# Eight-layer chain on one core: reciprocal roots of the layer norms moved to ScalarE (logarithm and exponential, one Newton step on VectorE)

## The chip, the cores and the metric

One core of one Trainium2 chip runs the whole program. The metric is device microseconds of one execution, given as the median of several. Five engines work side by side, each with its own instruction queue in program order: TensorE (PE), VectorE (DVE), ScalarE (ACT), GpSimd (POOL) and SyncE (SP, which here only issues DMAs). They hand work to each other through semaphores.

## The reference, cut to what matters

The residual stream x holds 4 x 256 = 1024 tokens of 256 features. Eight layers follow each other, and each one reads a layer norm of x and adds its result to x:

```
def _layernorm(x, axis=-1, eps=1e-05):
    m = jnp.mean(x, axis=axis, keepdims=True)
    v = jnp.var(x, axis=axis, keepdims=True)
    return (x - m) / jnp.sqrt(v + eps)
...
    x = x + _L0_xattn_ref(ctx_1024, _layernorm(x, axis=-1), ...)   # mamba
    x = x + _L0_ffn_ref(_layernorm(x, axis=-1), ...)               # ffn0
    x = x + _L1_xattn_ref(_layernorm(x, axis=-1), ctx_1024, ...)   # attn1
    x = x + _L1_ffn_ref(_layernorm(x, axis=-1), ...)               # ffn1
    x = x + _L2_xattn_ref(_layernorm(x, axis=-1), ctx_1024, ...)   # attn2
    x = x + _L2_ffn_ref(_layernorm(x, axis=-1), ...)               # attn3, then moe3
    x = x + _L3_xattn_ref(_layernorm(x, axis=-1), ctx_1024, ...)   # attn4
    x = x + _L3_ffn_ref(_layernorm(x, axis=-1), ...)               # ffn5
```

The names behind the # are those of the kernel's functions. The layer norm of the first line enters mamba only as a gate and is part of mamba's own code. The sixth line holds two more norms, RMS norms with a gain: one is joined with the layer norm (attn3), the other stands before its experts (moe3). So there are eight boundaries at which the reciprocal roots of 1024 tokens are taken: mamba to ffn0, ffn0 to attn1, attn1 to ffn1, ffn1 to attn2, attn2 to attn3, attn3 to moe3, moe3 to attn4, attn4 to ffn5.

## The kernel before, in words

x lies in SBUF as `g.X`, 128 partitions x 8 tiles x 256 features; tile i holds tokens 128 i to 128 i + 127. A norm makes `g.XN` (normalised rows) and then `g.XT`, its transpose, in four pieces of 128x512: pieces k = 0, 1 belong to tokens 0 to 511 (half 0), k = 2, 3 to tokens 512 to 1023 (half 1). The order of every engine's work is written out by hand: each layer gives one function per engine, and program() strings them together, so that an engine meets the instructions of a norm exactly where its queue has them.

`norm_halves` (L213) is the norm at most boundaries. VectorE: `measure` adds the last results of the layer before to x (`adds`), takes statistics of each tile (L251, bn_stats) and joins them (L254, bn_aggr); `root` (L257) takes the reciprocal root of the four tiles' variances, by `rsqrt_two` (L192): an addition of eps and eight steps that begin at a bit trick, and one more for minus mean times root (L269). Each of these ten instructions waits for the one before through a semaphore (`g.dve_steps`). VectorE does half 0, half 1, and then normalises tiles 4 and 5 (L240). ScalarE (L308) waits for half 0's root, normalises tiles 0 to 3 (L241, or L238 with the gain of moe3), copies the transposed pieces 0 and 1 out of PSUM (L317, or L319 with gain), waits for half 1's root, normalises tiles 6 and 7 and copies piece 2. TensorE (L294) transposes half 0 (L304) once ScalarE has done tiles 0 to 3, does the next layer's first work on half 0 (`between`), and then transposes half 1.

At ffn0 to attn1 the first half is `early`: ffn0 measures half 0 and takes its root within its own loop. At mamba to ffn0 the older `norm` (L325) does all eight tiles in one go, after the four additions at L839. attn3 has its own form (L2183, L2189, L2312): two roots per token in one go, rows of the norm split between ScalarE and VectorE. The norm of ffn1 (L1726) is a third form, and neither it nor mamba's own is touched; the change has to do with the seven other boundaries.

ScalarE's functions come in table sets, and a load (ACT_TABLE_LOAD) stands before an activation whose function the loaded set lacks. Before the change there are five such loads, all in mamba and ffn0.

Of the kernel before, what the change touches and what calls it, by code (L numbers as in the profile page):

```python
# [20 lines left out]
P = 128  # L21
B, S, D, C = 4, 256, 256, 128
TOK = B * S
# [110 lines left out]
def setup(g):  # L134
# [16 lines left out]
    def gpsimd(pool):  # L151
# [6 lines left out]

        pool.memset(g.before, 0.0).then_inc(s["before"], 1)
# [53 lines left out]
def norm_halves(g, src=None, dst=None, rms=False, gain=None, gain_in=None, banks=(0, 1, 2, 3), between=None, early=False, meanwhile=None):  # L213

# [10 lines left out]
    rstd0, own0, tail0, g_tr = g.n_rstd, g.n_own, g.n_tail, g.n_xt  # L225
    g.n_norm += 1
    g.n_rstd += 2
    g.n_own += 2
    g.n_tail += 6
    g.n_xt += 1  # L230
    g.xt_done = 2 * g.n_xt
    xt_at = lambda k: g.XT[:, k % 2, (k // 2) * HALF:(k // 2 + 1) * HALF]

# [9 lines left out]
    def measure(dve, h):  # L243
        per = len(adds) // 2
        for k in range(h * per, h * per + per):
# [9 lines left out]
        g.dve_steps(ins)  # L255

    def root(dve, h):  # L257
        step = g.dve_steps
        of = slice(4 * h, 4 * h + 4)
        mean, var = g.mv[:, of, 0], g.mv[:, of, 1]  # L260
        if rms:
            step(dve.tensor_tensor(g.t8a[:, of], mean, mean, ALU.mult))
            step(dve.tensor_tensor(g.var[:, of], var, g.t8a[:, of], ALU.add))
        ins = rsqrt_two(dve, step, g.rstd[:, of], g.var[:, of], g.t8a[:, of], g.t8b[:, of], 1e-5, g.var[:, of] if rms else var)
        if rms:
            ins.then_inc(s["norm_rstd"], 1)
        else:
            step(ins)
            dve.scalar_tensor_tensor(g.t8b[:, of], mean, -1.0, g.rstd[:, of], ALU.mult, ALU.mult).then_inc(s["norm_rstd"], 1)  # L269

    if early:
        g.first_half = dict(measure=lambda dve: measure(dve, 0), root=lambda dve: root(dve, 0))

    def vector(dve):
        for h in range(int(early), 2):
            measure(dve, h)
            root(dve, h)
        if rms:
            dve.wait_ge(s["norm_rstd"], rstd0 + 2)
# [14 lines left out]
        dve.wait_ge(s["norm_ready"], own0 + 2)  # L294
        dve.wait_ge(s["norm_tail"], tail0 + 6)

    def tensor(pe):
        for k in range(4):
            kt, h = k % 2, k // 2
            pe.wait_ge(s["norm_tail"], tail0 + (4, 6)[h])  # L300
            if h:
                pe.wait_ge(s["norm_ready"], own0 + 2)
# [3 lines left out]
            if k == 1:  # L306
                between(pe)

    def scalar(act):
        for h in range(2):  # L310
# [3460 lines left out]
```

## Time and profile before

| | |
|---|---|
| median of 3 runs | 1445.02 us (1442.9 to 1446.18) |
| the profiled execution, its own time | 1444.38 us |
| its span | 1442.7 us |
| TensorE busy | 1308.5 us (91%) |
| VectorE busy | 1019.7 us (71%) |
| ScalarE busy | 706.2 us (49%) |
| granted TensorE clock, mean | 0.948 |

The span is the time between the first and the last instruction of the profiled execution; the run's own time has 1.7 us around it. Busy time is a share over all layers, so it says little about one boundary; there the timeline and the chain of waits are read. In the timeline a row gives start, duration, engine, line, operation, what is written and read, how many were merged, and in brackets how long the engine had been idle and what ended that.

### The profile page before, as it was taken

The numbers are of one execution on the slowest core, as the hardware profiler recorded it, in microseconds if no ns is written. First come the engines' busy times: TensorE is split into PE (matmuls) and PEld (weight loads), VectorE is DVE, ScalarE is ACT, GpSimd is POOL, SyncE is SP. The second block draws the span as 40 slices with busy tenths as digits, with TensorE's granted clock in tenths as the row PEclk, the third lists the DMA queues.
The fourth block names the chain that finished last, engine by engine and source line by source line (L and its number), as shares of the span: only waits on it lengthen the run. The fifth ranks groups of instructions, "written<-read, shape, count | busy, mean of one in ns | idle before, by whom it ended". The sixth has DMA issues, their size and how long they took to land.

```text
span 1442.7 us, 20922 instructions
## 1 busy us (share of the span) xinstructions
PE 1308.5 (91%) x6697; PEld 921.1 (64%) x6697; DVE 1019.7 (71%) x2266; ACT 706.2 (49%) x1824; POOL 270.2 (19%) x256
## 2 busy tenths in 40 slices
PE   7799699989996668999999789987999999989997
PEld 4455465663342355766776789976888888765554
DVE  7999877988986877778777522236666666667664
ACT  5787424444774847455554112225666666623110
POOL 0677310010000003222220371111111111201000
PEclk9799889999998879999999699998999999989999
DMA  6589500034502000010105488855222221101330
GB/s 215 174 272 304 201 3 0 0 74 76 82 17 85 0 0 1 1 37 1 37 1 146 167 309 310 306 190 194 74 73 73 75 75 68 36 1 48 88 85 29
DMA packets 83572, 141.80 MB, mean 98 GB/s; under 512 B 45606, under 2 KB 57327, under 8 KB 78529
## 3 DMA queue, kind: packets, MB, share of 16 engines
q1 hardware_dynamic: 80528, 134.44, 29.4%
q0 software_dynamic: 1872, 4.22, 0.8%
q10 hardware_dynamic: 1088, 2.10, 0.4%
q8 instruction: 44, 0.72, 0.2%
q14 instruction: 40, 0.32, 0.1%
HBM read 105.32 MB, written 26.37 MB: 91 GB/s over the span
## 4 chain that ended last, share of the span: by engine, by line
PE 75%; DVE 13%; ACT 4%; issue 3%; DMA 2%; POOL 1%; SPq 1%; DVEq 0%; POOLq 0%; ACTq 0%
PE psum L3330 5%; PE psum L2507 5%; PE psum L2073 4%; PE psum L2827 4%; PE psum L963 4%; PE psum L2879 4%; PE psum L2857 4%; PE psum L2115 4%; PE psum L2892 3%; PE psum L600 3%; PE psum L3340 3%; PE psum L534 3%; PE psum L2518 2%; DVE roomB L1629 2%; PE psum L2105 2%
## 5 line engine op out<-in xcount | busy, mean ns | idle before, releaser
L2949 ACT ACTIVATE roomA<-psum,roomA 128x256 f32<-128x256 f32 x128 | 70.9, 559 | 87.2 <-DVE roomA L3016 86.8
L2170 ACT ACTIVATE roomA<-psum,roomA 128x128 f32<-128x128 f32 (+1 forms) x128 | 53.3, 427 | 84.3 <-DVE roomA L2245 84.1
L1629 DVE TENSOR_REDUCE roomB<-psum 128x2 f32<-128x512 f32 x128 | 81.4, 686 | 10.6 <-PE psum L1468 10.1
L2678 DVE SCALAR_TENSOR_TENSOR roomA<-roomA,psum 128x512 f32<-128x512 f32 x23 | 15.9, 690 | 102.3 <-ACT roomA L2567 102.2
L2036 POOL TENSOR_TENSOR roomA<-roomA 128x512 f32<-128x512 f32 x40 | 50.9, 1274 | 176.9 <-DVE roomA L2238 176.9
L879 POOL TENSOR_TENSOR roomA<-roomA 128x1024 f32<-128x1024 f32 (+1 forms) x32 | 74.6, 2332 | 26.7 <-DVE roomA L800 26.7
L2073 PE MATMUL psum<-own,roomB 128*128 128x512 f32 x160 | 75.0, 594 | 3.4 <-DVE roomA L2237 2.1
L3330 PE MATMUL psum<-roomA,roomB 128*112 128x512 f32 (+1 forms) x168 | 74.8, 593 | 0.3 <-DVE roomA L3558 0.3
L800 DVE TENSOR_TENSOR_SCAN roomA<-roomA,psum 128x512 f32<-128x512 f32 x64 | 74.4, 1204 | 0.3 <-ACT roomA L687 0.3
L2879 PE MATMUL psum<-roomA 128*128 128x256 f32 x256 | 67.6, 386 | 1.8 <-ACT roomA L2957 0.8
L2857 PE MATMUL psum<-roomA 128*128 128x256 f32 x256 | 65.6, 379 | 1.7 <-ACT roomA L2949 1.7
L963 PE MATMUL psum<-own,roomB 128*128 128x512 f32 x144 | 67.0, 610 | 0.0
L3438 ACT ACTIVATE roomA<-psum 48x512 f32<-48x512 f32 (+1 forms) x32 | 19.0, 594 | 97.8 <-PE psum L3330 97.8
L600 PE MATMUL psum<-roomA,own 128*128 128x512 f32 x128 | 62.6, 614 | 2.9 <-POOL roomA L879 2.9
L2827 PE MATMUL psum<-roomB,own 128*128 128x256 f32 x256 | 62.6, 389 | 1.6 <-DVE own L288 0.8
L534 PE MATMUL psum<-roomB,own 128*128 128x256 f32 x224 | 60.0, 398 | 1.2 <-DMA own<-x_dram 1.0
L3028 DVE COPY roomA<-psum 128x256 f32<-128x256 f32 x64 | 27.1, 423 | 46.6 <-PE psum L2879 46.1
L2115 PE MATMUL psum<-roomB,roomA 128*128 128x256 f32 x256 | 58.7, 379 | 0.8 <-DVE roomA L2262 0.8
L534 PEld LDWEIGHTS psum<-roomB,own 128*128 128x128 f32 x224 | 43.5, 198 | 24.1 <-issue 7.7
L2892 PE MATMUL psum<-roomB,roomA 128*128 128x256 f32 x256 | 58.0, 378 | 0.0
L2827 PEld LDWEIGHTS psum<-roomB,own 128*128 128x128 f32 x256 | 49.8, 196 | 9.6 <-issue 1.1
L2579 ACT COPY roomA<-psum 128x256 f32<-128x256 f32 x23 | 8.6, 374 | 95.1 <-PE psum L2518 95.1
(523 smaller groups left out, 3368.6 us busy)
## 6 DMA issues: line engine op xcount, KB each, us to landing
roomB<-m_w_dram SPq DMA_DIRECT2D x12, 1536.0 KB
roomA<-m_w_dram SPq DMA_DIRECT2D x11, 1536.0 KB, 8.7
roomA<-m_c_rows SPq DMA_DIRECT2D x32, 512.0 KB, 4.4
a_kv_ready<-roomB SPq DMA_DIRECT2D x28, 512.0 KB, 5.1
roomA<-a_kv_ready SPq DMA_DIRECT2D x8, 1024.0 KB, 4.8
roomA<-a_kv_ready SPq DMA_DIRECT2D x16, 512.0 KB, 4.2
roomB<-a_w_dram SPq DMA_DIRECT2D x4, 1280.0 KB, 5.7
roomB<-f_w_dram SPq DMA_DIRECT2D x8, 624.0 KB, 4.1
```

Source lines behind the costliest of these rows:

```text
L534: ins = pe.matmul(g.ps[:, at * HALF + i * 2 * P:at * HALF + (i + 1) * 2 * P], g.CT[:, t * P:(t + 1) * P], w_kv[:, place_of[r] // 2 * 2 + k ...
L600: pe.matmul(g.bank(Y_BANK + half), g.ident, hC[:, k % 2, half * HALF:(half + 1) * HALF], start=(k % NS == 0), stop=(k % NS == NS - 1), ski ...
L879: pool.tensor_tensor(hC[:, k % 2, whole], h[:, k % 2, whole], c_row[:, k % 3, whole], ALU.mult).then_inc(s["m_hc"], 1)
L963: ins = pe.matmul(g.bank(4 + 2 * (k % 2) + w), w_up[:, kt, e, w * HID:(w + 1) * HID], g.XT[:, kt, half * HALF:(half + 1) * HALF], start=(k ...
L1629: dve.tensor_reduce(maxneg[:, hp // 8, :, m, hp % 8], g.bank(m).rearrange("p (q k) -> p q k", k=S), AX.X, ALU.max, negate=True).then_inc(s ...
L2073: ins = pe.matmul(bank, w, g.XT[:, kt, half * HALF:(half + 1) * HALF], start=(kt == 0), stop=(kt == KD - 1))
L2115: ins = pe.matmul(g.bank(OUT)[:, r * D:(r + 1) * D], OT[:, n % 2, h, r * P:(r + 1) * P], wo[:, h, :], start=(h == 0), stop=(h == HQ - 1))
L2827: ins = pe.matmul(g.bank(bank)[:, i * 2 * P:(i + 1) * 2 * P], g.XT[:, kt, (2 * j + i) * P:(2 * j + i + 1) * P], w_q[:, kt, :], start=(kt = ...
L2857: ins = pe.matmul(g.bank(2 + n % 2)[:, qt * S:(qt + 1) * S], qT[:, q, i * P:(i + 1) * P], kT[:, q, b * S:(b + 1) * S], start=True, stop=True)
L2879: ins = pe.matmul(g.bank(5, S), V[:, q, (2 * b + kt) * P:(2 * b + kt + 1) * P], PT[:, n % 2, kt, :], start=(kt == 0), stop=(kt == 1))
L2892: ins = pe.matmul(g.bank(OB[k])[:, r * D:(r + 1) * D], OT[:, q, i * P:(i + 1) * P], w_o[:, q, :], start=(q == 0), stop=(q == 1))
L3330: ins = pe.matmul(g.bank(bank, rows=m), w[:, kt, at:at + m], xg[:, n % 2, kt, half * HALF:(half + 1) * HALF], start=(kt == 0), stop=(kt == ...
```

## The change

Each root of `norm_halves` and of attn3's norm is taken in three stages. VectorE measures a half and raises `norm_ready`. ScalarE then runs two small activations, Ln (with eps as bias) and Exp with scale -0.5, each waiting for the one before by a semaphore. VectorE `refine`s: three instructions of one Newton step, and minus mean times root. VectorE calls `refine` of half 0 inside the measurement of half 1, behind the wait for half 1's first addition to x. ScalarE has the root of half 1 in its queue behind the normalisation of tiles 0 to 3 and ahead of the copies of pieces 0 and 1. The first half of attn1 stays as it was (`early_root`), and moe3's and attn3's forms follow the same scheme. mamba to ffn0 now uses `norm_halves`; its four additions are handed to it one by one. Five explicit loads of table sets are added: three at the start of ScalarE's part of the norms of ffn0, attn1 and attn4 (a set with Ln and Exp) and two behind the norms of moe3 and ffn5 (the set with Exp and Tanh).

```diff
+LN_EXP, EXP_TANH = "natural_log_exp_and_others", "exp_and_others"
...
     def measure(dve, h):
...
             dve.wait_ge(sem, count)
+            if h == 1 and k == per and by_act[0]:
+                refine(dve, 0)
             for i in range(k * NT // len(adds), (k + 1) * NT // len(adds)):
                 ins = dve.bn_stats(out=g.stats[:, i, :], in_=src[:, i, :])
         g.dve_steps(ins)
         for i in range(4 * h, 4 * h + 4):
             ins = dve.bn_aggr(out=g.mv[:, i, :], in_=g.stats[:, i, :])
-        g.dve_steps(ins)
...
+        if rms:
+            g.dve_steps(ins)
+            mean, var = g.mv[:, of(h), 0], g.mv[:, of(h), 1]
+            g.dve_steps(dve.tensor_tensor(g.t8a[:, of(h)], mean, mean, ALU.mult))
+            ins = dve.scalar_tensor_tensor(g.var[:, of(h)], var, 1e-5, g.t8a[:, of(h)], ALU.add, ALU.add)
+        if by_act[h]:
+            ins.then_inc(s["norm_ready"], 1)
+            if not rms:
+                dve.wait_ge(s["norm_ready"], measured[h])
+                g.dve_steps(dve.tensor_scalar(g.var[:, of(h)], g.mv[:, of(h), 1], 1e-5, None, ALU.add))
+        else:
+            g.dve_steps(ins)
+
+    def refine(dve, h):
         step = g.dve_steps
+        y, v, t1, t2 = (a[:, of(h)] for a in (g.rstd, g.var, g.t8a, g.t8b))
+        dve.wait_ge(s["norm_rstd"], exp_done[h])
+        step(dve.tensor_tensor(t1, y, y, ALU.mult))
+        step(dve.scalar_tensor_tensor(t2, t1, -0.5, v, ALU.mult, ALU.mult))
+        ins = dve.scalar_tensor_tensor(y, t2, 1.5, y, ALU.add, ALU.mult)
+        if not rms:
+            step(ins)
+            ins = dve.scalar_tensor_tensor(t2, g.mv[:, of(h), 0], -1.0, y, ALU.mult, ALU.mult)
+        ins.then_inc(s["norm_rstd"], 1)
...
+    def root(act, h):
+        act.wait_ge(s["norm_ready"], measured[h])
         if rms:
+            ins = act.activation(g.t8a[:, of(h)], g.var[:, of(h)], ACT.Ln)
         else:
+            ins = act.activation(g.t8a[:, of(h)], g.mv[:, of(h), 1], ACT.Ln, bias=g.eps)
+        ins.then_inc(s["norm_tail"], 1)
+        act.wait_ge(s["norm_tail"], ln_done[h])
+        act.activation(g.rstd[:, of(h)], g.t8a[:, of(h)], ACT.Exp, scale=-0.5).then_inc(s["norm_rstd"], 1)
...
     def scalar(act):
+        if load:
+            act.preload_act_table_set(LN_EXP)
+        if by_act[0]:
+            root(act, 0)
         for h in range(2):
-            act.wait_ge(s["norm_rstd"], rstd0 + h + 1)
+            act.wait_ge(s["norm_rstd"], root_done[h])
             for i in ((0, 1, 2, 3), (6, 7))[h]:
                 apply(act, i).then_inc(s["norm_tail"], 1)
+            if h == 0:
+                root(act, 1)
             for k in ((0, 1), (2,))[h]:
                 act.wait_ge(s["xt_psum"], 4 * g_tr + k + 1)
...
 def ffn0(g):
-    head = norm(g)
+    head = norm_halves(g, load=True)
...
 def attn3(g):
         act.wait_ge(s["a3_small"], 48)
+        root(0)
         for half in range(2):
-            act.wait_ge(s["norm_rstd"], rstd0 + half + 1)
+            act.wait_ge(s["norm_rstd"], rstd0 + 2 * half + 2)
             for i in (2, 3):
                 rows(4 * half + i)
             if half == 0:
+                root(1)
                 columns(0)
...
     def measure_rows(dve, half):
         for k in range(2 * half, 2 * half + 2):
             dve.wait_ge(*adds[k](dve))
+            if k == 2:
+                refine_rows(dve, 0)
             for i in range(2 * k, 2 * k + 2):
                 ins = dve.bn_stats(out=g.stats[:, i, :], in_=g.X[:, i, :])
+            if k == 2:
+                rows_of_half(dve, 0)
...
 def moe3(g):
     def scalar(act):
+        act.preload_act_table_set(EXP_TANH)
```

## Rows read from the trace of the kernel before

**Rows 1.** Page, chain that ended last: shares of the span by engine.
```profile
PE 75%; DVE 13%; ACT 4%; issue 3%; DMA 2%; POOL 1%; SPq 1%; DVEq 0%; POOLq 0%; ACTq 0%
```
**Rows 2.** Timeline, moe3 to attn4: start, us, engine, line, what, [idle before].
```profile
975.64 0.17 DVE L195 TENSOR_SCALAR own<-own 128x4 f32<-128x4 f32 x1
...
977.42 0.16 DVE L269 SCALAR_TENSOR_TENSOR own<-own 128x4 f32<-128x4 f32 x1
977.50 0.48 DVE L2687 SCALAR_TENSOR_TENSOR own<-roomA,own 128x256 f32<-128x256 f32 x1
977.62 2.07 ACT L241 ACTIVATE own<-own 128x256 f32<-128x256 f32 x4 [7.77 <-DVE own L269]
...
982.48 5.85 PE L2827 MATMUL psum<-roomB,own 128*128 128x256 f32 x16 [0.77 <-ACT own L317]
...
983.21 0.38 DVE L254 BATCH_NORM_AGGREGATE own<-own 128x2 f32<-128x6 f32 x4
```
**Rows 3.** Timeline, ffn1 to attn2.
```profile
515.64 0.59 ACT L1851 COPY roomA<-psum 128x512 f32<-128x512 f32 x1 [0.27 <-PE psum L1813]
...
516.24 0.74 DVE L1902 SCALAR_TENSOR_TENSOR own<-psum,roomA,own 128x512 f32<-128x512 f32 x1
516.35 2.07 ACT L241 ACTIVATE own<-own 128x256 f32<-128x256 f32 x4
...
519.24 0.38 DVE L254 BATCH_NORM_AGGREGATE own<-own 128x2 f32<-128x6 f32 x4
...
520.55 3.75 PE L1925 MATMUL psum<-roomA,own 128*128 128x256 f32 x8 [0.77 <-ACT own L317]
```
**Rows 4.** Timeline, ffn0 to attn1.
```profile
292.63 0.63 ACT L1036 ACTIVATE roomA<-roomA 128x512 f32<-128x512 f32 x1
...
297.23 1.07 ACT L317 COPY own<-psum 128x512 f32<-128x512 f32 x2 [2.01 <-PE psum L304]
...
298.44 1.97 PE L1425 MATMUL psum<-roomB,own 128*128 128x256 f32 x8 [0.82 <-ACT own L317]
299.49 0.38 DVE L254 BATCH_NORM_AGGREGATE own<-own 128x2 f32<-128x6 f32 x4
...
303.03 1.09 PE L304 MATMUL psum<-own 128*128 128x128 f32 x8 [2.62 <-ACT own L241]
```
**Rows 5.** Timeline, mamba to ffn0.
```profile
165.91 2.47 DVE L839 TENSOR_TENSOR own<-own,psum 128x512 f32<-128x512 f32 x4
...
174.03 1.58 ACT L403 ACTIVATE own<-own 128x256 f32<-128x256 f32 x3 [14.26 <-DVE own L362]
...
179.90 6.97 PE L972 MATMUL psum<-roomB,own 128*128 128x8 f32 x32 [0.87 <-DVE own L377]
```
**Rows 6.** Timeline, attn2 to attn3.
```profile
535.37 3.67 PE L2073 MATMUL psum<-own,roomB 128*128 128x512 f32 x8 [0.97 <-ACT own L2189]
...
539.05 0.59 ACT L2162 ACTIVATE roomA<-psum 64x512 f32<-64x512 f32 x1
```
**Rows 7.** Timeline, attn4 to ffn5.
```profile
1280.80 0.38 DVE L254 BATCH_NORM_AGGREGATE own<-own 128x2 f32<-128x6 f32 x4
1280.93 0.59 ACT L317 COPY own<-psum 128x512 f32<-128x512 f32 x1 [0.93 <-PE psum L304]
```
**Rows 8.** Groups by line, ScalarE: count, busy us, mean ns, idle before.
```profile
L677 ACT ACT_TABLE_LOAD x1 | 1.3, 1283 | 0.0
L687 ACT ACT_TABLE_LOAD x1 | 1.3, 1283 | 0.0
...
L2550 ACT ACTIVATE roomA<-roomA 128x64 f32<-128x64 f32 x1 | 0.3, 256 | 8.3 <-DVE roomA L2619 8.3
L649 ACT ACTIVATE roomA<-roomB 128x32 f32<-128x32 f32 x1 | 0.2, 229 | 4.7 <-DMA roomB<-m_dt_dram 4.7
```
**Rows 9.** Busy time by stretch: us, PE, PEld, DVE, ACT, POOL, granted clock, DMA.
```profile
519.50:525.50 6.00, 5.23 (x17) 4.16 (x16) 2.40 (x14) 2.25 (x5) 0.00 (x0) 0.50 0.00 0
...
304.50:307.00 2.50, 2.50 (x7) 1.94 (x6) 2.43 (x9) 0.41 (x1) 0.00 (x0) 0.50 0.94 175
```

More of the change, by code:

```diff
@@ L157, in gpsimd @@
         pool.tensor_copy(g.identb, g.ident).then_inc(s["ident"], 1)
+        pool.memset(g.eps, 1e-5)
         pool.memset(g.before, 0.0).then_inc(s["before"], 1)
@@ L225, in norm_halves @@
     rstd0, own0, tail0, g_tr = g.n_rstd, g.n_own, g.n_tail, g.n_xt
+    by_act = (int(not early), 1)
+    measured = (own0 + by_act[0], own0 + sum(by_act))
+    ln_done = (tail0 + by_act[0], tail0 + by_act[0] + 4 + 1)
+    exp_done = (rstd0 + 1, rstd0 + by_act[0] + 2)
+    root_done = (rstd0 + by_act[0] + 1, rstd0 + by_act[0] + 3)
+    tails = (tail0 + by_act[0] + 4, tail0 + sum(by_act) + 6)
+    owned = own0 + sum(by_act) + 2
     g.n_norm += 1
-    g.n_rstd += 2
-    g.n_own += 2
-    g.n_tail += 6
+    g.n_rstd = root_done[1]
+    g.n_own = owned
+    g.n_tail = tails[1]
     g.n_xt += 1
@@ L276, in vector @@
             measure(dve, h)
-            root(dve, h)
-        if rms:
-            dve.wait_ge(s["norm_rstd"], rstd0 + 2)
+        refine(dve, 1)
+        dve.wait_ge(s["norm_rstd"], root_done[1])
         for i in (4, 5):
@@ L835, in vector, with add_back @@
         dve.wait_ge(s["m_k_squared"], 32)
-        for b in range(4):
-            dve.wait_ge(s["m_back"], b + 1)
-            xs = g.X[:, 2 * b:2 * b + 2, :].rearrange("p i d -> p (i d)")
-            dve.tensor_tensor(xs, xs, g.bank(4 + b), ALU.add).then_inc(s["layer_done"], 1)
+    def add_back(dve, b):
+        dve.wait_ge(s["m_back"], b + 1)
+        xs = g.X[:, 2 * b:2 * b + 2, :].rearrange("p i d -> p (i d)")
+        dve.tensor_tensor(xs, xs, g.bank(4 + b), ALU.add).then_inc(s["layer_done"], 1)
+        return s["layer_done"], base + b + 1
     def gpsimd(pool):
@@ L885, in gpsimd @@
                 open_gate(4 + k - 18)
+    base = g.done_count
+    g.last_adds = [lambda dve, b=b: add_back(dve, b) for b in range(4)]
+    g.last_done = lambda dve, sem, count: None
     g.done_count += 4
@@ L1681, in attn1 @@
     base = g.done_count
-    head = norm_halves(g, banks=(4, 5, 2, 3), between=lambda pe: [queries(pe, i) for i in range(2)], early=True)
+    head = norm_halves(g, banks=(4, 5, 2, 3), between=lambda pe: [queries(pe, i) for i in range(2)], early=True, load=True)
     xt_done = g.xt_done
@@ L2195, in residual, with root @@
                .then_inc(s["norm_tail"], 1)
+        def root(half):
+            act.wait_ge(s["norm_ready"], own0 + 3 * half + 1)
+            act.activation(flat_half(ta, half), flat_half(nv, half), ACT.Ln).then_inc(s["norm_tail"], 1)
+            act.wait_ge(s["norm_tail"], tail0 + 3 * half + 1)
+            act.activation(flat_half(nr, half), flat_half(ta, half), ACT.Exp, scale=-0.5).then_inc(s["norm_rstd"], 1)
         act.wait_ge(s["a3_small"], 48)
+        root(0)
         for half in range(2):
-            act.wait_ge(s["norm_rstd"], rstd0 + half + 1)
+            act.wait_ge(s["norm_rstd"], rstd0 + 2 * half + 2)
             for i in (2, 3):
@@ L3074, in attn4 @@
     g.done_count += 1
-    head = norm_halves(g, banks=(2, 3, 4, 5), between=lambda pe: first_jobs(pe))
+    head = norm_halves(g, banks=(2, 3, 4, 5), between=lambda pe: first_jobs(pe), load=True)
     xt_done = g.xt_done
@@ L3628, in program @@
         g.var, g.rstd, g.t8a, g.t8b = (own.take(NT) for _ in range(4))
+        g.eps = own.take(1)
         g.roomA = sb("roomA", 25600)
```

157 lines of the change are left out of this document (38 added, 119 removed).

## The prediction

> **What bounds the kernel now.** I read the page's chain of waits first, by engine: three quarters of the span hang on TensorE, an eighth on VectorE [rows 1]. What a boundary costs is then read in the timeline, in the few microseconds in which TensorE waits for a norm. At each of them the same picture stands: VectorE runs its ten root instructions one behind the other, ScalarE starts tiles 0 to 3 right behind the last, then come the transposes, ScalarE's copies of pieces 0 and 1, and 0.14 us behind the second copy TensorE's next work [rows 2, 3]. The ten take 977.58 - 975.64 = 1.94 us, about 0.2 each, of which 0.17 is the instruction [rows 2]. That is the most that one root can give back. Half 1 mostly hides: TensorE is still at `between` when it is ready. So the first question at every boundary is when piece 1 of half 0 is copied.
>
> **The new root by itself.** Two small activations replace six of VectorE's ten steps. The nearest rows are 0.23 us (32 columns) and 0.26 us (64 columns) [rows 8]; four columns with a bias read per partition I set at 0.30 for Ln and 0.25 for Exp, with hand-overs 0.65 us together. From above, one of 256 columns takes 0.52 [rows 2], so the pair lies between 0.5 and 1.15. VectorE keeps four dependent steps in `refine`, 0.77, and adds eps beside ScalarE. With both engines free a root takes 0.65 + 0.77 = 1.42 instead of 1.94: 0.5 gained. Three things in the order of the queues take that back: `refine` of half 0 stands behind the next addition to x; root 0 stands behind whatever ScalarE has still to do for the layer before; and root 1, which needs all of half 1 measured, stands in ScalarE's queue ahead of the copies of half 0. Behind it wait piece 0, piece 1, TensorE's `between` and half 1's transposes.
>
> **moe3 to attn4.** Measurement ends at 975.62. VectorE adds eps (0.2), does the two instructions of tile 4's addition (0.48 each and a hand-over, 1.0) and then `refine` (0.77): ScalarE starts tile 0 at 977.65, no earlier than the 977.62 of before [rows 2]. From the addition's start to the end of half 1's measurement was 983.59 - 977.50 = 6.1 us; the addition now precedes the root, so 5.05 us are left behind `refine`: it ends at 982.7. Root 1 ends at 983.3, two copies (0.59 each, as in [rows 7]) at 984.5, `between` starts at 984.6 instead of 982.48: **+2.1**. Those 16 matmuls set the end there (TensorE goes from them straight to half 1's transposes), and the half clock they begin in may last longer, for which I add 0.3.
>
> **ffn1 to attn2.** ScalarE's last copies for ffn1 run until 516.23 [rows 3], while the half is measured at 514.34 (ten steps before 516.32). Root 0 so ends at 516.75, VectorE waiting; `refine` ends at 517.53 and tile 0 starts at 517.57 instead of 516.35, 1.2 later. From there half 1 needs 519.62 - 516.98 = 2.6 us (the 0.74 of its first addition is done), ending at 520.15; root 1 ends at 520.8, copies at 522.0, `between` at 522.1 instead of 520.55: +1.55. Its eight matmuls ran at a granted clock of 0.50 [rows 9], the lower level of 1.2 GHz, and a later start puts more of the stretch behind them at 2.4 GHz, which gives 0.25 back: **+1.3**.
>
> **ffn0 to attn1.** Half 0 keeps its old root. The table load (1.28 [rows 8]) starts when ScalarE's last activation of ffn0 ends, at 293.26; tiles 0 to 3 end at 296.6, 1.3 later than before, and TensorE, which had other work until then, loses 0.1. But root 1 needs half 1 measured, at 299.87 [rows 4]; it ends at 300.5, the copies (1.07) at 301.5 instead of 298.3, and the queries of tiles 0 and 1 run from 301.65 to 303.6. They had filled a wait. Now half 1's transposes follow them at 303.6 instead of 303.03: **+0.6**. Without the block half 1 would have gained the 0.5 of the root.
>
> **mamba to ffn0.** The one norm becomes two halves. Additions and statistics take turns at 1.4 us per pair of tiles, as at the other boundaries; half 0 is measured at 169.2, `refine`d at 170.9, half 1 at 173.5; root 1 ends at 174.1 and `refine` at 174.9; ScalarE does tiles 6 and 7 at 175.6 after two copies, the last copy lands at 179.2 and the logits start at 179.35 instead of 179.90 [rows 5]: **-0.5**. The table load lies in ScalarE's 14.26 us of idle time there. SP's weight loads, which wait for the last addition, start some 4 us later; they feed ffn0's loop and attn1, tens of microseconds on.
>
> **attn2 to attn3.** The same block moves `columns(0)` and with it TensorE's first projection from 535.37 to 537.1, 1.7 later. Yet the first drain of a projection started at 539.05, when ScalarE had done half 1's rows, not when its four matmuls (half of 3.67) were over [rows 6]. They now end at 538.95, and half 1's rows at 538.1. The second projection is late by 0.5. I take **+0.2**, between -0.9 (the rotation, no longer disturbed, starts sooner) and +1.9 (the projection falls into a half clock).
>
> **attn3 to moe3, attn4 to ffn5.** In the second the measurement of half 1 ended at 1281.18 and the first copy started at 1280.93 [rows 7]: VectorE's saving brings root 1's end to 1281.0, level with the copy. `refine` behind one addition of 0.7 gains 0.2 of 1.94. I take **-0.1** there and **+0.1** at moe3, which repeats it without eps; 0.3 either way each. The two loads behind these norms lie in idle time: ScalarE had 8.3 us before moe3's first Exp [rows 8].
>
> **Sum.** -0.5 + 0.6 + 1.3 + 0.2 + 0.1 + 2.4 - 0.1 = +4.0 us. The profiled execution took 1444.38 (span 1442.7 and 1.7 around it), 0.64 below the median; +4.0 makes it 1448.4, and the median 1445.02 becomes 1449.0. Each 0.1 us of root moves six blocked places by 0.1, so the bounds of the pair give -0.9 to +3.0.
>
> **Table loads, row against rule.** In mamba an Ln got a load of 1.28 us, and the Exp behind it another [rows 8]: two loads for a pair. The Trainium skill ("ScalarE: Activation LUTs", section on table sets) says that Ln and Exp share one set, so that the pair needs one load. By the rule the thirteen roots on ScalarE add no load beyond the five named ones; the row shows that this depends on which set is asked for. That gives rival 4.
>
> **Rivals.**
> 1. *Only the root's length counts, faster.* The place is every boundary, the price 0.5 x 7 = 3.5 us: 1441.5. It decides if ScalarE is free for each root and half 1 is measured before piece 0 is transposed. For it: VectorE's root lies before the start of ScalarE's tiles everywhere. Against: [rows 3, 4] show ScalarE busy and half 1 measured after the copies. 0.15.
> 2. *The half clock is met less often, no change.* At attn2 the stretch from 519.5 to 525.5 ran at 0.50 with TensorE busy for 5.23 us [rows 9]. So did 2.5 us behind attn1's transposes. If all of that falls at 2.4 GHz, half of it comes back: 4.0 - 2.6 - 1.25, and the time is 1445.2. Against: waits before these matmuls become longer, not shorter. 0.12.
> 3. *The half clock is met more often, slower still.* TensorE's waits at attn1 and attn3 grow from 0.8 to 3.9 and from 1.0 to 2.8 us. If attn1's queries (1.97) and transposes (1.09) double [rows 4], 3.1 come on top: 1452.1; attn3's first projection (1.84) as well would make it 1453.9. 0.20.
> 4. *Ln and Exp each load their table.* 13 x 2 x 1.28 = 33 us, nearly all exposed: 1482. 0.03.
>
> **Numbers.** My forecast has 0.50, with its own range 1446.5 to 1451.5. A measurement of this kernel tells 0.2%, 2.9 us, from no change, so slower begins at 1447.9. Faster is rival 1, 0.15. Within 0.2% are rival 2 and the low side of mine, 0.12 + 0.13. Slower is the rest, 0.37 + 0.20 + 0.03 = 0.60. The range 1441.8 to 1454.0 takes in rivals 1 (in part), 2 and 3 and leaves about 0.15 out.
>
> **What would show it.** Right: at attn4 ScalarE's copies of pieces 0 and 1 directly behind an Exp, and `between` 2 us later against the end of moe3's additions; at attn2 VectorE idle before its Newton step until ScalarE's copies end; at attn1 the queries behind the measurement of half 1; ten loads of tables, none at a root. Wrong: copies before root 1; ScalarE's pair over 1.15 us; attn4's `between` no later. It fails as a whole if the later starts are caught up behind the boundaries, where some other wait ends last.

## The result, and the profile after

The changed kernel takes 1452.13 us (median of 13 runs, 1446.16 to 1456.09), the kernel before 1445.11 (13 runs, 1439.78 to 1449.40, interleaved with them). The ratio is 1.0041, with a 95% interval of 1.0027 to 1.0056: 3.9 to 8.1 us slower. The forecast was 1449.0, slower, with 1441.8 to 1454.0 as the range. The sign came out. The size was too small, +4.0 against +5.9 by the ratio and +7.0 by the medians, and some terms that make up that sum were wrong in opposite directions.

Each execution has its mean granted clock on record, and by it those of the changed kernel fall into two groups. Five took 1446.2 to 1449.1 us at a clock of 0.941 to 0.944; eight took 1451.1 to 1456.1 at 0.933 to 0.939. Their means are 2.3 and 8.9 us above the 1444.75 of the kernel before. Of the kernel before, 84 executions taken with the experiments have their clock on record: 83 show 0.941 or more, one 0.939. So the greater part of the loss, 4.1 of the 6.4 us between the means, lies in executions that meet a lower clock, and the forecast of +4.0 falls between the groups: only one of the 13 executions is within 2 us of 1449.0.

The chain of waits (page, shares by engine) hardly moves against [rows 1]; a loss of 0.4% can't be found there.

```profile
PE 76%; DVE 13%; ACT 5%; issue 3%; DMA 2%; POOL 1%; SPq 0%; DVEq 0%; POOLq 0%; ACTq 0%
```

So I compared TensorE's matmuls, which stand in the same order in all kernels here: the start of a matmul in a trace, counted from the trace's first matmul, minus the same for the kernel before. The table gives what this difference gained since the row above, stretch by stretch. "Again" is a second profile of the changed kernel; the other columns are experiments below. Two of them have all their roots on VectorE, as before: "halves" changes mamba to ffn0 alone, "wait" moe3 to attn4 alone.

```
from the row above to ...            changed   again   copies first   combined   halves    wait
ffn0's first logits                    -1.89   -1.62          -1.55      -0.35    -0.40   +0.61
attn1's first bf16 product (L1413)     +0.15   +0.28          -0.95      -2.63    -0.32   -1.84
attn1's last matmul (L1462)            +5.64   +1.21          +1.36       0.00    +0.18   +0.44
ffn1's last group (L1750)              +0.84   +1.45          +1.26      +1.25    +1.78   +1.16
attn2's first sums                     +1.24   +1.24          +1.25      +0.66    +0.67   +0.66
attn3's first projection               +1.09   +1.32          -0.42      +0.31    +0.07   -0.01
attn3's first output product           +0.17   -1.17          -1.03      -0.93     0.00    0.00
moe3's last matmul                     -2.00   -0.50          -2.91      -2.59    -0.32   -0.20
attn4's first queries                  +1.79   +1.82          +0.04      -0.57    -0.01   +4.40
attn4's first output product           +1.96   +1.98          +0.33      +0.14    +0.34   -0.29
ffn5's first logits                    -0.47   -0.61          -0.97      -1.23    -0.27   +0.35
end                                     0.00   -0.01          +3.30      +3.31    +1.05   +0.20
sum                                    +8.52   +5.39          -0.29      -2.63    +2.76   +5.47
```

The first row is no price of the change: steps of -0.3 to -1.7 us arise within the first 10 us of mamba in all six columns, and of that the change touches nothing but one small memset on GpSimd. The last two columns show how far a row can move where nothing was changed: +1.2 and +1.8 at ffn1's last group, +0.7 at attn2's first sums. The rows to explain are those that repeat in both profiles of the changed kernel and go beyond that: attn1's body (1.2 at least), attn2 (+1.24), attn3's first projection (+1.1, +1.3), attn4 (+1.8 and +2.0).

Timeline of the changed kernel, moe3 to attn4, for [rows 2] (start, us, engine, line, what, idle before):

```profile
980.66 0.30 ACT L299 ACTIVATE own<-own 128x4 f32<-128x4 f32 x1 [3.85 <-DVE own L262]
980.86 0.48 DVE L2657 SCALAR_TENSOR_TENSOR own<-roomA,own 128x256 f32<-128x256 f32 x1
980.99 0.21 ACT L302 ACTIVATE own<-own 128x4 f32<-128x4 f32 x1
...
981.90 0.16 DVE L280 TENSOR_TENSOR own<-own 128x4 f32<-128x4 f32 x1
...
982.69 2.07 ACT L247 ACTIVATE own<-own 128x256 f32<-128x256 f32 x4 [1.49 <-DVE own L285]
...
984.82 1.97 PE L336 MATMUL psum<-own 128*128 128x128 f32 x8 [11.00 <-ACT own L247]
...
987.65 0.30 ACT L299 ACTIVATE own<-own 128x4 f32<-128x4 f32 x1 [2.88 <-DVE own L262]
987.98 0.20 ACT L302 ACTIVATE own<-own 128x4 f32<-128x4 f32 x1
988.09 1.06 ACT L355 COPY own<-psum 128x512 f32<-128x512 f32 x2
...
989.29 6.68 PE L2797 MATMUL psum<-roomB,own 128*128 128x256 f32 x16 [2.50 <-ACT own L355]
```

Both halves of the forecast stand here. The new root is ready at 981.2, and VectorE starts the Newton step at 981.90, behind the addition of 980.86; tile 0 starts 2.03 us behind the first step after the measurement (980.66), against 977.62 - 975.64 = 1.98 before. And the copies (L355) follow directly behind the Exp of half 1, 1.3 us after the transposes ended (984.82 + 1.97 = 986.79). From the end of half 0's measurement to attn4's first matmuls it is 989.29 - 980.66 = 8.63 us, before it was 982.48 - 975.64 = 6.84.

Changed kernel, ffn0 to attn1, for [rows 4]:

```profile
298.41 1.05 ACT L355 COPY own<-psum 128x512 f32<-128x512 f32 x2
...
299.61 3.36 PE L1370 MATMUL psum<-roomB,own 128*128 128x256 f32 x8 [3.75 <-ACT own L355]
...
302.81 1.04 PE L336 MATMUL psum<-own 128*128 128x128 f32 x8
```

The copies follow half 1's Exp (298.30 to 298.51), and the queries, behind them, take 3.36 us instead of 1.97, at a granted clock of 0.58 between 299.6 and 303.0. From ffn0's last matmul to half 1's transposes the boundary takes 1.71 us more than before, and 1.75 in the second profile. The kernel before runs the 3.4 us from 304.2 at 0.50, the changed one at 1.00, and that gives 1.7 back before the first bf16 product: the table's +0.15 and +0.28 are the balance.

Changed kernel, ffn1 to attn2, for [rows 3]:

```profile
518.11 2.00 ACT L1796 COPY roomA<-psum 128x512 f32<-128x512 f32 x4
518.47 0.38 DVE L262 BATCH_NORM_AGGREGATE own<-own 128x2 f32<-128x6 f32 x4
...
520.01 0.30 ACT L299 ACTIVATE own<-own 128x4 f32<-128x4 f32 x1
520.35 0.21 ACT L302 ACTIVATE own<-own 128x4 f32<-128x4 f32 x1
520.65 0.16 DVE L280 TENSOR_TENSOR own<-own 128x4 f32<-128x4 f32 x1 [0.82 <-ACT own L302]
...
521.44 2.07 ACT L247 ACTIVATE own<-own 128x256 f32<-128x256 f32 x4 [0.89 <-DVE own L285]
...
523.57 1.97 PE L336 MATMUL psum<-own 128*128 128x128 f32 x8 [4.65 <-ACT own L247]
...
526.30 3.75 PE L1870 MATMUL psum<-roomA,own 128*128 128x256 f32 x8 [0.77 <-ACT own L355]
```

The Ln stands idle-free behind ScalarE's last copy for ffn1, 1.16 us after the half was measured, and VectorE waits 0.82 us for it. So tile 0 starts 2.59 us behind the measurement (521.44 - 518.85), against 2.01 before (516.35 - 514.34): 0.58 of the row's 1.24. The other 0.66 is the clock that half 0's transposes met. They took 1.97 us here, and before:

```profile
518.48 1.30 PE L304 MATMUL psum<-own 128*128 128x128 f32 x8 [2.88 <-ACT own L241]
```

In "halves" and "wait", whose roots here are VectorE's, the transposes took 1.97 too, and the row is +0.67 and +0.66.

Changed kernel, attn2 to attn3, for [rows 6]:

```profile
540.75 0.21 ACT L2146 ACTIVATE roomA<-roomA 128x8 f32<-128x8 f32 x1
540.87 1.25 ACT L2134 ACTIVATE own<-psum,roomB 128x512 f32<-128x512 f32 x2
...
542.21 8.36 PE L2018 MATMUL psum<-own,roomB 128*128 128x512 f32 x12 [2.66 <-issue]
...
546.00 0.59 ACT L2107 ACTIVATE roomA<-psum 64x512 f32<-64x512 f32 x1 [2.91 <-PE psum L2018]
```

The columns again follow the Exp. But the projection's first matmuls, 0.46 us each before (3.67 for eight), take 0.85 now, and the drain waits 2.91 us for them.

The granted clock of such stretches (windows: us, PE, PEld, DVE, ACT, POOL, clock, DMA), for [rows 9]:

```profile
343.50:356.50 13.00, 13.00 (x93) 4.17 (x94) 7.78 (x15) 6.10 (x8) 0.00 (x0) 0.50 0.12 23
542.00:548.00 6.00, 5.79 (x7) 2.52 (x8) 1.08 (x4) 2.27 (x5) 0.00 (x0) 0.50 0.00 0
978.50:995.00 16.50, 7.68 (x22) 6.14 (x23) 9.96 (x36) 5.13 (x12) 0.34 (x3) 0.50 0.65 229
1005.50:1008.50 3.00, 2.71 (x13) 2.71 (x14) 0.00 (x0) 2.76 (x5) 2.92 (x2) 0.51 0.83 318
```

All four are at 1.2 GHz. The kernel before has none in attn1's body and none at attn3's start, and at attn4 one of 13.7 us, where the changed kernel has one of 17.1 and another of 3.4.

ScalarE's groups (count; busy us, mean ns), for [rows 8]:

```profile
L343 ACT ACT_TABLE_LOAD x3 | 3.8, 1283 | 0.7 <-ACT roomA L2556 0.7
L299 ACT ACTIVATE own<-own 128x4 f32<-128x4 f32 x9 | 2.7, 298 | 26.4 <-DVE own L262 26.4
L302 ACT ACTIVATE own<-own 128x4 f32<-128x4 f32 x11 | 2.3, 206 | 0.3
```

Ln 0.30, Exp 0.21, and ten loads in all, none at a root: the pair was priced well (0.50 to the end of Exp, 0.6 to VectorE).

### The profile page after: what moved, and what is told of

Read it like the earlier page. It is cut to its first block, busy times and chain, and to the rows that moved or that the text cites. A ratio compares the mean times of both kernels' runs of the same rounds, so it can differ in the third digit from the quotient of the medians.

```text
span 1450.4 us, 20909 instructions
## 1 busy us (share of the span) xinstructions
PE 1316.7 (91%) x6697; PEld 922.5 (64%) x6697; DVE 1009.0 (70%) x2205; ACT 720.5 (50%) x1859; POOL 269.9 (19%) x257
## 4 chain that ended last, share of the span: by engine, by line
PE 76%; DVE 13%; ACT 5%; issue 3%; DMA 2%; POOL 1%; SPq 0%; DVEq 0%; POOLq 0%; ACTq 0%
PE psum L2476 5%; PE psum L3300 5%; PE psum L2018 5%; PE psum L908 4%; PE psum L2849 4%; PE psum L2797 4%; PE psum L2827 4%; PE psum L2060 4%; PE psum L2862 3%; PE psum L540 3%; PE psum L3310 3%; PE psum L474 3%; PE psum L2487 3%; PE psum L2050 2%; DVE roomB L1574 2%
## 5 line engine op out<-in xcount | busy, mean ns | idle before, releaser
L1574 DVE TENSOR_REDUCE roomB<-psum 128x2 f32<-128x512 f32 x128 | 81.6, 686 | 13.7 <-PE psum L1413 13.3
L2018 PE MATMUL psum<-own,roomB 128*128 128x512 f32 x160 | 78.1, 615 | 3.6 <-issue 2.7
L908 PE MATMUL psum<-own,roomB 128*128 128x512 f32 x144 | 67.2, 612 | 0.0
```

The costliest lines, as they stand in the source:

```text
L908: ins = pe.matmul(g.bank(4 + 2 * (k % 2) + w), w_up[:, kt, e, w * HID:(w + 1) * HID], g.XT[:, kt, half * HALF:(half + 1) * HALF], start=(k ...
L1574: dve.tensor_reduce(maxneg[:, hp // 8, :, m, hp % 8], g.bank(m).rearrange("p (q k) -> p q k", k=S), AX.X, ALU.max, negate=True).then_inc(s ...
L2018: ins = pe.matmul(bank, w, g.XT[:, kt, half * HALF:(half + 1) * HALF], start=(kt == 0), stop=(kt == KD - 1))
```

## The experiments

Two theories. The first is the prediction's: the order of ScalarE's queue makes the loss, root 1 ahead of the copies of half 0 above all. The second is its rival: what counts is where TensorE meets the half clock, above all the new stretch in attn1's body, and that falls by chance. Times are medians, ratios are to the kernel before on the same chip.

**Copies first, everywhere.**

```diff
         for h in range(2):
...
-            if h == 0:
-                root(act, 1)
             for k in ((0, 1), (2,))[h]:
...
+            if h == 0:
+                root(act, 1)
...
             if half == 0:
-                root(1)
                 columns(0)
+                root(1)
```

> The changed kernel with ScalarE's root of half 1 moved behind the copies of pieces 0 and 1, in norm_halves and in attn3; all else as changed. Theory 1 (the place of root 1 in ScalarE's queue is what costs): at attn4 the copies start with the end of half 0's transposes (986.79 in the changed kernel's trace) instead of behind the Exp (988.09), so the first work on half 0 comes 1.3 us sooner; at attn3 the columns start at about 539.6 instead of 540.87, 1.3 sooner; at attn1 the queries fill a wait again, 0 to 0.5; at attn2 nothing, since there the copies already follow the transposes. Sum -2.6 to -4.5 us, 1447.5 to 1449.5, ratio to before 1.0015 to 1.003. Theory 2 (the half clock costs: a stretch of 13.7 us at a granted clock of 0.50 in attn1's body, from 343 us on, which the kernel before lacks and which put 5.6 us on the span): the time follows that stretch and not the order of the queue: 1451 to 1453 with the stretch in the trace, 1445 to 1447 without it.

1446.18 us, ratio 1.0010 (0.9998 to 1.0021), where the changed kernel had 1.0041 and 1.0052. Some 4.5 to 6 us come back for moving each boundary's pair of activations, a little more than expected. Three of the 12 executions have a clock of 0.940 or less, where eight of 13 had it. In the table attn3's and attn4's rows return to about zero or below. It still isn't faster than before, for two reasons. Some 16 us behind ffn5's first logits a new stretch of 6.8 us at 0.50 costs 3.3; the two other kernels with copies first everywhere, below, lose 3.3 and 2.8 there. And at mamba to ffn0 the move costs: from mamba's last matmul to the first logits, which need both halves, it takes 1.0 us more than before here (0.7 and 0.8 in those two), and 0.4 less in the six traces that have root 1 ahead of the copies and the five loads.

**Each place alone.** The same move at attn4, at attn3, and at attn1 only (an argument of norm_halves, or attn3's two lines).

> The changed kernel with root 1 behind the copies of pieces 0 and 1 at moe3 to attn4 alone. Theory 1 with the clock behind it (a later first block of attn4 also stays longer at a granted clock of 0.50: 17.1 us and 3.4 more in the changed kernel against 13.7 in the kernel before and with all copies first): from the steps between TensorE's first and later matmuls in the run with all copies first, +0.04 and +0.33 against +1.80 and +1.96, 3.4 us less, 1448.7. Delay alone, the clock by chance: 1.3 to 1.8 less, 1450.5. Theory 2 (attn1's stretch is all that counts): no change, 1452.

> The changed kernel with root 1 behind the column copies at attn2 to attn3 alone. With all copies first the step to attn3's first projection was -0.27 instead of +1.42 and the one behind it -1.04 instead of +0.18, so 1.7 to 2.9 us less are expected, 1449.2 to 1450.4, and no stretch at 0.50 at attn3's start (6.8 us in the changed kernel). The prediction's own term for this place was +0.2, so by it hardly anything should come back: 1452.

> The changed kernel with root 1 behind the copies of pieces 0 and 1 at ffn0 to attn1 alone. If the late queries there are what leads to the stretch at 0.50 in attn1's body (13.7 us in the changed kernel, 3.4 in the one with attn2's root on VectorE, none in the three others), the body gives back 1.4 to 5.6 us: 1446.5 to 1450.7, and its trace has no such stretch. If that stretch comes by chance (one transfer of a_shifts that landed after 2.4 instead of 1.4 us), the gain is that of the boundary, 0 to 0.5: 1451.6 to 1452.1. With the runs on attn3 and attn4 alone the three gains should add up to some 6 us, what all together gave.

| place | median us | ratio (95%) | clock 0.940 or less |
|---|---|---|---|
| attn4 | 1447.73 | 1.0024 (1.0007 to 1.0040) | 5 of 12 |
| attn3 | 1448.72 | 1.0031 (1.0013 to 1.0048) | 5 of 12 |
| attn1 | 1447.20 | 1.0015 (1.0000 to 1.0030) | 3 of 12 |

All three ratios lie under the changed kernel's 1.0041, but the intervals overlap with its own, so the times alone price no single place. Together they would be 7.7 us under 1.0041 x 1445, against 4.5 for all at once, which is within what intervals of 2 us either way allow but no proof that the prices add. The traces are sharper. Copies first at attn4 alone (timeline):

```profile
978.33 0.30 ACT L299 ACTIVATE own<-own 128x4 f32<-128x4 f32 x1 [3.89 <-DVE own L262]
...
984.49 0.59 ACT L355 COPY own<-psum 128x512 f32<-128x512 f32 x1 [0.27 <-PE psum L336]
...
985.22 5.69 PE L2799 MATMUL psum<-roomB,own 128*128 128x256 f32 x16 [0.77 <-ACT own L355]
985.32 0.30 ACT L299 ACTIVATE own<-own 128x4 f32<-128x4 f32 x1 [0.24 <-DVE own L262]
```

The measurement's end to the first matmuls takes 985.22 - 978.33 = 6.89 us instead of 8.63, the stretch at 0.50 lasts 13.7 us as before, and attn4's two rows are +0.04 and -0.15 instead of +1.8 and +2.0. In the five traces of kernels that have the block here and their loads in place, the first row lies at +1.77 to +1.88; in five without it, at -0.57 to +0.04. The second row doesn't part the kernels so well: with the block it is +0.3 in the kernel with copies first at attn3 alone, +1.4 to +2.0 in the four others, and +1.6 without the block in the last kernel below. It goes with a second stretch of 3.4 us at 0.50: the five traces at +1.4 to +2.0 have it, and of the others only the kernel without the explicit loads, at +1.5.

Copies first at attn3 alone:

```profile
537.61 3.67 PE L2018 MATMUL psum<-own,roomB 128*128 128x512 f32 x8 [0.96 <-issue]
```

Eight matmuls at full speed again, and no stretch at 0.50 there.

Copies first at attn1 alone:

```profile
297.72 1.07 ACT L355 COPY own<-psum 128x512 f32<-128x512 f32 x2 [0.76 <-PE psum L336]
298.94 1.97 PE L1372 MATMUL psum<-roomB,own 128*128 128x256 f32 x8 [0.82 <-ACT own L355]
...
302.79 1.09 PE L336 MATMUL psum<-own 128*128 128x128 f32 x8 [1.89 <-ACT own L247]
```

The queries fill the wait for half 1 again. From ffn0's last matmul to half 1's transposes the boundary takes 0.56 us less than before, in this and in the three other kernels with copies first here, and 1.7 to 2.1 more in the five with the block and their loads. attn1's body takes 1.45 more all the same.

**The suspected cost alone, in the kernel before.**

```diff
+            if hold and h == 0:
+                act.wait_ge(s["norm_rstd"], rstd0 + 2)
             for k in ((0, 1), (2,))[h]:
```

> The kernel before with one wait added, at moe3 to attn4: ScalarE waits for VectorE's root of half 1 ahead of the copies of pieces 0 and 1. No logarithm, no exponential, no table load. This is the suspected cost alone and larger: half 1 is measured at 983.59 in the trace of before, its ten steps end at 985.5, so the copies end at 986.7 and attn4's first block starts at 986.9 instead of 982.48. Theory 1: +4.4 us, and 0.3 to 2 more where the block then stays longer at 0.50: 1449 to 1451. Rival (the cost lies in ScalarE's roots or in the clock by chance, and a later first block is caught up behind the boundary): within 1 us of before.

```profile
986.37 0.16 DVE L269 SCALAR_TENSOR_TENSOR own<-own 128x4 f32<-128x4 f32 x1
986.56 1.07 ACT L319 COPY own<-psum 128x512 f32<-128x512 f32 x2 [5.91 <-DVE own L269]
...
987.78 5.56 PE L2829 MATMUL psum<-roomB,own 128*128 128x256 f32 x16 [5.11 <-ACT own L319]
```

1448.28 us, ratio 1.0020 (1.0011 to 1.0029). The step at attn4's first queries is +4.40, as worked out, and nothing of it is caught up in the trace (+5.0 at attn4's end, +0.8 ahead of the wait). The ratio says 1.6 to 4.2 us, somewhat less, and the median is under the 1449 to 1451 expected. None of its 11 executions has a clock under 0.946, so this loss is mostly the delay itself. No logarithm is needed for it: a wait in that place is enough.

**attn2's half 0 back on VectorE**, one more argument that calls the old root there.

> The changed kernel with the root of half 0 at attn2 back on VectorE (ten steps); all else as changed. Theory 1: the Ln there started at 520.01, 1.16 us behind the end of the measurement (518.85), because ScalarE was still copying for ffn1; refine ended at 521.41. VectorE's ten steps would end at about 520.8, so tiles 0 to 3 come 0.6 us sooner, and attn2's first sums 0.6 to 1.0 sooner. Expected -0.6 to -1.2 us, 1451 to 1451.5 if nothing else differs. Theory 2 (half clock stretches decide): no change that can be told, 1446 or 1452 according to whether attn1's body holds the stretch at 0.50.

1452.86 us, ratio 1.0052 (1.0037 to 1.0068). The step is +0.75 instead of +1.24, so 0.5 is given back where 0.6 to 1.0 was expected; the time can't show it, and seven of the ten executions have a clock of 0.940 or less. The trace also says why it isn't more: root 1 there now ends after the transposes and holds the copies up.

**The halves from mamba to ffn0 alone, in the kernel before.**

> The kernel before with one part of the change alone: the norm from mamba to ffn0 in halves (all roots on VectorE, no table loads added, the other boundaries as before). The prediction's term for that boundary was -0.5 us with the new root; with the old root (1.94 instead of 1.42 us, in half 0 alone on the path) 0 is expected: 1444.5 to 1446, the first logits at the same distance from mamba's end within 0.5 us. Theory 2 in its strong form (what comes earlier or later there moves attn1's body into a stretch at half clock) expects 1450 here, with the stretch from 343 us on in the trace.

1445.28 us, ratio 1.0007 (0.9989 to 1.0024): no difference, and no long stretch at 0.50 in attn1. Two of the 12 executions took 1451.8 and 1455.3 us, at a clock of 0.939 and 0.937: the low clock can come with the old roots too.

**The changed kernel again.**

> The changed kernel once more, as it is. Its trace had a stretch of 13.7 us at 0.50 in attn1's body, behind a wait of 0.77 us for the first transfer of a_shifts, which landed after 2.4 us. If both come with the change, they are there again and the body takes 5.6 us more than before; if the stretch is a matter of chance, the body takes 1.2 to 1.7 more, as in five other runs where the transfer landed as late but the clock did not fall for long, and the span is 4 us shorter. Ratio to before 1.0027 to 1.0056 again either way.

1452.23 us, ratio 1.0052 (1.0037 to 1.0067). Its profile is the third column of the table: attn2, attn3's start and attn4 as in the first, but no stretch at 0.50 in attn1's body, and the body +1.21 instead of +5.64. So that stretch doesn't come in every execution. But it can't be struck from the change's price either. This profiled execution (1449.02 us, clock 0.941) is one of the two at a higher clock in this run, the first one (1452.13, 0.938) was of the other group; and of the changed kernel's 19 executions 12 have a clock of 0.940 or less, against one of 84 of the kernel before. Of all 13 traces, the two with the lowest clock (0.938, and 0.930 without the explicit loads) hold a stretch of 13.7 us in attn1's body, and none of the eleven others does, at 0.941 and more. Whether the low executions that have no trace hold it too is not shown. What repeats in both profiles is the late transfer. First a_shifts transfers and the wait for them, changed kernel again, then kernel before (SPq rows: issue on SP's queue):

```profile
335.58 0.35 SPq L1330 DMA_DIRECT2D a_shifts<-roomB  x1
338.00 0.56 SPq L1334 DMA_DIRECT2D roomA<-a_shifts  x2
...
340.12 0.39 PE L1425 MATMUL psum<-roomA,roomB 51*128 51x256 bf16 x4 [0.92 <-DMA roomA<-a_shifts]
```

```profile
337.11 0.35 SPq L1385 DMA_DIRECT2D a_shifts<-roomB  x1
338.56 0.56 SPq L1389 DMA_DIRECT2D roomA<-a_shifts  x2
```

The first write lands after 2.4 us here and 1.4 there, and TensorE waits 0.92. In the eight traces where it landed after 2.4 to 2.5, attn1's body took 1.2 to 1.7 us more than before in six, and 5.6 and 5.9 in the two that also fell to 0.50 for 13.7 us; in the four where it landed after 1.4 to 1.5, -0.2 to +0.4. The write was late in all kernels with the new roots except the combined one and the one with two edits more, below, and in none with the old roots. What delays it stands in the DMA view (first profile of the changed kernel, 328 to 342 us):

```profile
q14 instruction: 1, 0.01, 0.2%
...
a_shifts<-roomB SPq DMA_DIRECT2D x1, 24.0 KB, 2.4
```

In each of the eight traces one 8 KB packet of the queue that the profile calls instruction starts 1.03 to 1.07 us behind the issue of the write and lasts 0.38 to 0.55 us; the last of the write's own packets ends 1.5 to 1.7 us behind the issue. In the five traces with a prompt write no such packet lies between issue and landing, and the last packet ends at 1.1. With the old roots the instruction packet came 2.2 to 3.4 us ahead of the write, in the combined kernel and the last one 2.2 to 2.5 behind its issue, when it had landed. That accounts for half of the lost microsecond; the rest, between the last packet and the landing, and why the two meet in just these kernels, stay open.

**Without the five explicit loads.**

> The changed kernel without the five explicit loads of table sets; loads then stand where the compiler puts them. The fourth rival of the prediction took its price from two rows of mamba, where a Log and the Exp behind it got a load each: if that holds, 13 roots x 2 loads x 1.28 us come on top, nearly all exposed, 1475 to 1485. If one set with both functions is found by the compiler without being told, the number of loads stays near ten and the time at 1450 to 1454. In between: a load only where the functions used before lie in another set, some 3 to 6 us on the path, 1455 to 1458.

1477.52 us, ratio 1.0229 (1.0200 to 1.0258). ScalarE's groups:

```profile
L302 ACT ACT_TABLE_LOAD x11 | 14.1, 1283 | 0.2
L299 ACT ACT_TABLE_LOAD x9 | 11.5, 1283 | 0.7 <-ACT roomA L2553 0.6
L2142 ACT ACT_TABLE_LOAD x2 | 2.6, 1283 | 4.1 <-DVE roomA L2284 4.1
L2144 ACT ACT_TABLE_LOAD x2 | 2.6, 1283 | 0.0
L297 ACT ACT_TABLE_LOAD x2 | 2.6, 1283 | 5.2 <-DVE own L267 5.1
```

26 loads for 13 pairs: the prediction's fourth rival, told apart from the change by those five lines. With the joint set loaded by hand there is no load at any root. The Trainium skill ("ScalarE: Activation LUTs", section "Rules for kernel authors") gives the joint set as one load instead of two; the trace of the changed kernel agrees with that rule, and this run shows that the set isn't chosen without being asked for.

**Combined:** copies first, attn2's half 0 on VectorE, and the Newton step of half 0 ahead of the next addition to x.

```diff
         for k in range(h * per, h * per + per):
+            if h == 1 and k == per and by_act[0]:
+                refine(dve, 0)
             sem, count = adds[k](dve)
...
             dve.wait_ge(sem, count)
-            if h == 1 and k == per and by_act[0]:
-                refine(dve, 0)
```

> The changed kernel with three edits: root of half 1 behind the copies of pieces 0 and 1, attn2's root of half 0 on VectorE, and the Newton step of half 0 ahead of the next addition to x instead of behind it (norm_halves and attn3). Theory 1: -2.6 to -4.5 for the first, -0.6 to -1.2 for the second, and for the third 0.65 us sooner start of half 0 at moe3 to attn4 (addition 1.0 no longer ahead, 0.35 of waiting for ScalarE instead), 0.3 to 0.5 at ffn0, moe3 and ffn5; in all -4 to -7 us against the changed kernel, 1445 to 1448. At best each of five roots gives the 0.5 us by which 1.42 is less than 1.94, so 1442.5 is the floor by these terms. Theory 2: 1451 or 1445, by whether attn1's body has the stretch at half clock.

1441.50 us, ratio 0.9970 (0.9959 to 0.9982): faster than both, by some 4.3 and 10 us. At attn4:

```profile
971.21 0.30 ACT L299 ACTIVATE own<-own 128x4 f32<-128x4 f32 x1 [3.83 <-DVE own L262]
...
972.64 2.08 ACT L247 ACTIVATE own<-own 128x256 f32<-128x256 f32 x4 [0.89 <-DVE own L285]
...
977.50 6.01 PE L2799 MATMUL psum<-roomB,own 128*128 128x256 f32 x16 [0.77 <-ACT own L355]
```

Tile 0 starts 972.64 - 971.21 = 1.43 us behind the measurement, the 1.42 of the prediction's free root, and the first matmuls come after 6.29 instead of 6.84 before: here the 0.5 arrives. The time is a microsecond under the 1442.5 that was expected as the floor, so the roots alone don't make it. None of its 12 executions has a clock of 0.940 or less. The third edit was not run alone; all that is on record for it is the step from copies first (1.0010) to this kernel, which attn2's root shares.

**Two edits more:** attn3's Newton step behind the addition again, and attn1's table load behind the copies.

> The combined kernel (copies first, attn2's half 0 on VectorE, Newton step ahead of the next addition) with two edits: in attn3 the Newton step of half 0 stands behind the addition again, as in the changed kernel, and at attn1 the load of the table set stands behind the copies of pieces 0 and 1 instead of ahead of tiles 0 to 3. Theory 1: the two steps at attn3's start were +0.33 and -0.92 in the combined kernel, and -0.27 and -1.04 in both runs with the addition first, so 0.7 us come back; at attn1 TensorE was busy until 295.89 in the combined kernel, 0.05 from the end of tiles 0 to 3 at 295.79, so 0 to 0.2 there. Expected 0.7 to 0.9 us under the combined kernel: ratio to before 0.9963 to 0.9966, some 1440.6 where before takes 1445. Theory 2 (the place of half clock stretches decides such small amounts): within 2 us of the combined kernel on either side, with stretches in other places.

1442.17 us, ratio 0.9983 (0.9970 to 0.9995). attn3's steps came out about as expected (-0.35 and -1.28 in the table's rows), but no more than that: attn1's start and attn4 met the half clock more (-1.0 instead of -2.6, and +1.6 instead of +0.1). The expected 0.9963 to 0.9966 was missed, and the time isn't under the combined kernel's. Half a microsecond can't be placed in this kernel by such edits.

## Why the prediction was right, and where not

- **The block (right).** Root 1 ahead of the copies costs what was worked out: +1.8 at attn4's first block against +2.1, and moving it back returns it. The experiment with a wait alone shows that the place in the queue, and not the kind of root, does it.
- **The number (in part luck).** 1449.0 lies between two groups of executions, some 1447 and 1454, that differ by the clock. The sum holds delays at full price and adds 0.3 us for the clock; measured, the group at the higher clock is 2.3 us above before and the one at the lower 8.9. The order of the queue works both ways: the wait alone costs its delay at an unchanged clock, and moving the pair behind the copies takes the executions at 0.940 or less from 12 of 19 to 3 of 12. How the loss divides between the two, and which stretches make up the 6.6 us between the groups, is not shown.
- **The half clock behind attn4 (mis-sized).** It stood in the sum with 0.3; the first output product is late by another 2.0 in both profiles. Copies first at attn4 alone takes it to -0.15, but a kernel that keeps the block has +0.3, the one with the wait alone -0.3, and one without the block +1.6. So the late start is neither needed nor enough for it, and what decides it stays open.
- **ffn1 to attn2 (the place right, the size by luck).** +1.24 twice, against +1.3, with the rows named: ScalarE's copies, VectorE's wait, refine. But tile 0 starts 0.58 later and not 1.2, for ScalarE was free 1.16 us behind the measurement and not 1.9; the other 0.66 is the half clock in the transposes, which two kernels with the old roots have as well, where I had forecast that the clock gives 0.25 back.
- **attn2 to attn3 (the step failed).** "I take +0.2": the later projection was to end before its drain was due. That held only at full clock. It met 0.50 and the drain waited 2.91 us. The bound of +1.9 named exactly this; the table has +1.26 and +0.15 for both rows together, and -1.45 with copies first, so the block costs 1.6 to 2.7 here.
- **ffn0 to attn1 (too cheap, and too narrow).** The boundary costs +1.7 in both profiles instead of +0.6, since the queries behind the block ran mostly at half clock (3.36 us for 1.97, a part of rival 3); a stretch at half clock that falls away behind it gives the 1.7 back, which was rival 2's. Without the block half 1 does gain the root's half microsecond (-0.56 in four traces). More cost lies further on, in the body, with the late a_shifts write: +1.2 as a rule, +5.6 in one profile. I had looked no further than the boundary.
- **mamba to ffn0 (right).** From the first addition to the first logits it is 13.60 us (164.18 to 177.78) against 13.99 in [rows 5]: -0.4, foreseen -0.5.
- **attn3 to moe3, attn4 to ffn5 (too dear).** +0.1 and -0.1; the rows have -2.0 and -0.5 for the first, -0.5 and -0.6 for the second. The -2.0 goes with a stretch at 0.50 that lasted 13.7 us and another of 3.4, instead of one of 23.9; the second profile has 23.9 and no such gain.
- **Rivals.** The first, that only the root's length counts, was given 1441.5, which is what the combined kernel takes. That is a coincidence: its rows are -2.6 at attn1's start, -2.6 up to moe3's end and +3.3 in ffn5, and not 0.5 at each boundary. The third, more half clock, was given 0.20, and its 1452.1 is nearer to the median than my own number; of its places attn1's queries and attn3's projection did fall to 0.50, attn1's transposes did not. The fourth was one edit away.

## What to carry to other kernels

When work moves to another engine, its place in that engine's queue is part of its price: an instruction that waits for the second half must not stand ahead of one that the first half needs, where the next layer starts on the first half alone. Where it needs both, as at mamba to ffn0, the second half's instruction goes first. Where a shorter chain is handed across engines, put its last link ahead of the next independent work, or the gain is spent waiting behind that. And read a boundary's price some tens of microseconds further on as well, since a later start can meet a lower clock.

## What the runs showed of the hardware

- A later start can change the clock of what follows: with the block at attn3, which starts its first projection 0.8 to 1.8 us later than the kernels with copies first there, that projection ran partly at 0.50 in all five traces (for 6.8 us in four, 3.4 in one), and in none of the four where the copies went first.
- The same program meets the half clock in other places in each execution: in attn1's body 13.7 us in one profile of the changed kernel and none in the other. Its 13 executions lie in two groups, 6.6 us apart in their means, by the clock that was granted (0.941 to 0.944, and 0.933 to 0.939).
- A 24 KB write to DRAM landed after 1.4 us in five traces and 2.4 to 2.5 in the eight where one 8 KB packet of the instruction queue (0.38 to 0.55 us) fell among its last packets. attn1's body took 1.2 us more and upwards with it, and at most 0.4 without.
- An activation of four columns takes 206 ns, and 298 with a bias read per partition (Ln in both cases); the activation behind a table load of 1283 ns starts 0.02 us after it (291.34 + 1.28, then 292.64).
